# A decoder layer on eight cores: turning the first slot's Hadamard features by SBUF-to-SBUF transfers

**Profile.** One profiled execution on the slowest core, in us unless ns is written; L12 is line 12 of the kernel. 1 busy time (PEld: TensorE's weight loads), 2 busy tenths in 40 slices (PEclk: granted clock), 3 DMA queues, 4 the chain that ended last, 5 costly groups with the idle time before them and its releaser, 6 DMA issues.

```text
span 144.2 us, 3285 instructions; the slowest of 8 cores (141.7 to 144.2 us)
## 1 busy us (share of the span) xinstructions
PE 133.8 (93%) x1234; PEld 106.4 (74%) x1234; DVE 107.0 (74%) x218; ACT 101.4 (70%) x184; POOL 2.8 (2%) x10
## 2 busy tenths in 40 slices
PE   7849999999999999998999999989999999999940
PEld 7729888775757687966477385838999999899930
DVE  0337842089977997878779887899998879886871
ACT  4265623366988696868689878999898798588700
POOL 0000000000000000000000010002000000000011
PEclk9995999999999999999999999999999999999995
DMA  4999989999995000191000591002940000000012
GB/s 135 221 322 309 314 288 361 329 316 348 345 329 193 2 0 0 45 377 60 0 0 0 141 382 68 0 2 41 370 177 5 0 0 5 0 0 5 0 69 77
DMA packets 5054, 20.32 MB, mean 141 GB/s; under 512 B 816, under 2 KB 1072, under 8 KB 3376
## 3 DMA queue, kind: packets, MB, share of 16 engines
q1 hardware_dynamic: 5040, 20.12, 41.7%
HBM read 19.60 MB, written 0.52 MB: 140 GB/s over the span
## 4 chain that ended last, share of the span: by engine, by line
PE 81%; DMA 5%; DVE 4%; issue 3%; ACT 3%; SPq 1%; POOLq 0%; POOL 0%; ACTq 0%; DVEq 0%
PE banks L974 10%; PE banks L922 8%; PE banks L848 6%; PE banks L850 6%; PE banks L849 6%; PE banks L996 5%; PE banks L950 5%; PE banks L986 5%; PE banks L960 5%; PE banks L909 5%; DMA w_raw<-w_qk 5%; PE banks L932 4%; PE banks L912 3%; PE banks L890 2%; PE banks L886 2%
## 5 line engine op out<-in xcount | busy, mean ns | idle before, releaser
L510 ACT ACTIVATE exps<-banks,neg_max 128x512 f32<-128x512 f32 (+1 forms) x32 | 18.2, 580 | 7.8 <-DVE neg_max L680 7.8
L680 DVE TENSOR_REDUCE neg_max<-banks 128x2 f32<-128x1024 f32 (+1 forms) x16 | 14.7, 953 | 7.1 <-PE banks L912 7.1
L922 PE MATMUL banks<-ident,exps 128*128 128x128 f32 x96 | 13.4, 276 | 0.6 <-ACT exps L510 0.6
L848 PE MATMUL banks<-xT_lo,wqkv_hi 128*128 128x512 f32 (+1 forms) x32 | 12.1, 377 | 2.0 <-DVE wqkv_lo L590 2.0
L922 PEld LDWEIGHTS banks<-ident,exps 128*128 128x128 f32 x96 | 10.8, 140 | 3.2 <-issue 2.8
L590 DVE TENSOR_TENSOR wqkv_lo<-w_raw,wqkv_hi 128x512 fp32r<-128x512 f32 (+1 forms) x8 | 7.6, 957 | 6.4 <-ACT wqkv_hi L462 5.5
L850 PE MATMUL banks<-xT_hi,wqkv_hi 128*128 128x512 f32 (+1 forms) x32 | 11.0, 343 | 0.0
L849 PE MATMUL banks<-xT_hi,wqkv_lo 128*128 128x512 f32 (+1 forms) x32 | 10.9, 340 | 0.0
L996 PE MATMUL banks<-hadamards,y1T 128*128 128x128 f32 x64 | 8.5, 279 | 0.3 <-ACT y1T L564 0.3
L863 PE MATMUL banks<-ones 128*128 128x128 f32 x40 | 7.8, 372 | 1.1 <-DVE ones L597 1.1
L848 PEld LDWEIGHTS banks<-xT_lo,wqkv_hi 128*128 128x128 f32 x32 | 6.0, 189 | 3.6 <-DVE wqkv_lo L590 2.5
(11 more groups left out here) (144 smaller groups left out, 308.6 us busy)
## 6 DMA issues: line engine op xcount, KB each, us to landing
gate_raw<-gate SPq DMA_DIRECT2D x4, 1024.0 KB, 16.5
up_raw<-up SPq DMA_DIRECT2D x4, 1024.0 KB, 20.0
...
x_raw<-x_T SPq DMA_DIRECT2D x4, 256.0 KB, 8.3
w_raw<-w_v SPq DMA_DIRECT2D x4, 256.0 KB, 8.4
...
```

What stands on the lines that cost most here:

```text
L510: act.activation(exps[s][:, j, :], src[:, 0:Q if s == 0 else T], ACT.Exp, bias=neg_max[:, g, s, j:j + 1], accum_out=sums_of[:, g, s, j:j + ...
L680: dve.tensor_reduce(neg_max[:, g, s, j - 1:j + 1], every_bank[:, QUAD[j - 1]:QUAD[j] + 1, 0:Q if s == 0 else T], AX_X, ALU.max, negate=Tru ...
L848: pe.matmul(out, lhs[0], rhs[1], start=start, stop=False)
L922: ins = pe.transpose(out[:, at:at + P], exps[s][:, j, pos * P:(pos + 1) * P], ident[:])
```

**Starting point.**

- time, median of three runs: 146.57 us
- the profiled execution: time, span of its slowest core (core 4): 146.0 us, 144.2 us
- spans of the other seven cores: 141.7 to 142.6 us
- mean granted TensorE clock: core 4, the other cores: 0.978, 0.989 to 0.994
- busy on core 4: TensorE, VectorE, ScalarE: 133.8 us (93%), 107.0 us (74%), 101.4 us (70%)
- share of the chain that ended last: TensorE: 81%

**Task.**

```python
def act_quant(x):                     # per row
    scale = 128 / clip(max(abs(x), axis=-1), 1e-5)
    return clip(round(x * scale), -128, 127) / scale

def weight_quant(w):                  # one scale for the whole matrix
    scale = 1 / clip(mean(abs(w)), 1e-5)
    return clip(round(w * scale), -1, 1) / scale

def bitlinear(x, w):   return act_quant(x) @ weight_quant(w).T
def h_bitlinear(x, w): return act_quant(fwht(x)) @ weight_quant(w).T   # Walsh-Hadamard over 2048

def ffn(x):
    return h_bitlinear(silu(bitlinear(x, w_gate)) * bitlinear(x, w_up), w_down)

x = layernorm(x + causal_attention(x, w_qkv, w_o))
# energy = (ctx Wq + bq)(ctx Wk + bk)^T, and x @ softmax(energy)^T
x = layernorm(x + cross_attention(x, ctx, Wq, bq, Wk, bk))
x = layernorm(x + ffn(x))
```

**Patch.** For slot 0, `h1` multiplies the other way round (the Hadamard matrix is the stationary operand), so that its result has features on the partitions; its copy is plain, and 16 transfers from SBUF to SBUF, started by SyncE after all four copies, bring 8 partitions each to 128 partitions, in place of `t2`. Slot 1 keeps `t2`, with another column order of the copy. The Kronecker product of the 16-point matrix and the host's order of the rows of `w_down` change with it. The scales of the weights are taken from the mean itself and not from reciprocals of reciprocals, and the total over four columns is summed on TensorE. The list of steps and `DVE_TURNS` are new throughout; the three warm-up blocks have 10, 8 and 5 products, where they had 10, 5 and 5.

```diff
-WARM = (10, 5, 5)
+WARM = (10, 8, 5)
-    c[:, H16:H16 + P] = np.kron(hadamard(FT), np.eye(P // FT))
+    c[:, H16:H16 + P] = np.kron(np.eye(P // FT), hadamard(FT))
...
+    do(("scaled", 0, 3), at(S1, "gate", 1, 0), at(O0, "gate", 1, 1), ("silu", 0, 3), at(M0, "factor", 1))
+    do(("inner", 0, 2), ("inner", 0, 3), ("scaled", 1, 0), at(W0, "h1", 0, 1), ("silu", 1, 0), ("scaled", 1, 1))
+    do(at(M1, "up", 1, 0), ("inner", 1, 0), at(S0, "h1", 0, 2), ("silu", 1, 1), at(O1, "h1", 0, 3), ("abs", 2, 3))
+    do(at(S1, "up", 1, 1), ("inner", 1, 1), at(M0, "gate", 1, 2), at(S0, "gate", 1, 3), ("scaled", 1, 2))
+    do(at(O1, "h1", 1, 0), at(M0, "total", 2), at(O0, "up", 1, 2), ("scaled", 1, 3), at(W0, "up", 1, 3), ("scale", 2))
+    do(("t_round", 2, 0), ("t_clip", 2, 0), ("silu", 1, 2), ("silu", 1, 3), at(W1, "h2", 0, 0), ("inner", 1, 2))
+    do(("inner", 1, 3), ("t_round", 2, 2), ("t_round", 2, 1), at(M1, "h1", 1, 1), at(S0, "h1", 1, 2))
+    do(at(O1, "h1", 1, 3), ("t_clip", 2, 1), at(S1, "h2", 0, 1), at(S0, "h2", 0, 2), ("y_max", 0, 0), ("t_clip", 2, 2))
...
+            for n in range(NS):
+                wait_emptied(sp, ("h1", 0, n))
+            for n in range(NS):
+                for b in range(4 * n, 4 * n + 4):
+                    sp.dma_start(shuffled[:, b, :], y1[0][b * (P // FT):(b + 1) * (P // FT), :]).then_inc(shuffle_landed[n], 16)
...
-                    act.copy(y1[s][:].rearrange("p (b t j) -> p t b j", b=FT, t=FT)[:, 4 * n:4 * n + 4],
-                             src[:, :].rearrange("p (t b j) -> p t b j", t=4, b=FT)).then_inc(emptied[bank], 1)
+                    if s == 0:
+                        act.copy(y1[0][:, n * 512:(n + 1) * 512], src[:, :]).then_inc(emptied[bank], 1)
+                    else:
+                        act.copy(y1[1][:].rearrange("p (b j t) -> p t b j", b=FT, t=FT)[:, 4 * n:4 * n + 4],
+                                 src[:, :].rearrange("p (t b j) -> p t b j", t=4, b=FT)).then_inc(emptied[bank], 1)
...
-                    dve.tensor_reduce(m, ps[at][:, 0:4], AX_X, ALU.add).then_inc(emptied[at], 1)
+                    link(dve.tensor_scalar(m, ps[at][:, 0:1], 1.0 / (FF * D), Q_EPS, ALU.mult, ALU.max))
+                    dve.reciprocal(w_scale[:, k:k + 1], m).then_inc(scale_ready, 1)
+                    dve.tensor_scalar(mean_part[:, k:k + 1], ps[at][:, 0:1], 1.0 / (FF * D * QB), Q_EPS / QB,
+                                      ALU.mult, ALU.max).then_inc(emptied[at], 1)
...
-                    link(dve.tensor_scalar(c(1), c(1), QB, None, ALU.mult))
-                    link(dve.reciprocal(c(2), c(1)))
-                    link(dve.tensor_scalar(c(3), c(2), w_inv[:, 0:1], None, ALU.mult))
-                    dve.tensor_scalar(factor_diag[:, s, :], ident[:], c(3), None, ALU.mult).then_inc(factor_ready, 1)
+                    dve.tensor_scalar(factor_diag[:, s, :], ident[:], c(0), mean_part[:, 0:1], ALU.mult, ALU.mult).then_inc(factor_ready, 1)
...
-                    link(dve.tensor_scalar(c(6), c(6), QB, None, ALU.mult))
-                    link(dve.reciprocal(c(8), c(6)))
-                    link(dve.tensor_scalar(c(8), c(8), w_inv[:, 2:3], None, ALU.mult))
+                    link(dve.tensor_scalar(c(8), c(5), mean_part[:, 2:3], None, ALU.mult))
...
-                    for j in range(4):
-                        ins = pe.matmul(out[:, j * P:(j + 1) * P], innerT[:, n, j * P:(j + 1) * P], h128, start=True, stop=True)
+                    if s == 0:
+                        ins = pe.matmul(out[:, :], h128, innerT[:, n, :], start=True, stop=True)
+                    else:
+                        for j in range(4):
+                            ins = pe.matmul(out[:, j * P:(j + 1) * P], innerT[:, n, j * P:(j + 1) * P], h128, start=True, stop=True)
...
-                    wait_emptied(pe, ("t2", s, n))
+                    if s == 0:
+                        pe.wait_ge(shuffle_landed[n], 64)
+                    else:
+                        wait_emptied(pe, ("t2", s, n))
                     for j in range(4):
-                        ins = pe.matmul(out[:, j * P:(j + 1) * P], y1T[:, n % 2, j * P:(j + 1) * P], h16, start=True, stop=True)
+                        turned = shuffled[:, 4 * n + j, :] if s == 0 else y1T[:, n % 2, j * P:(j + 1) * P]
+                        ins = pe.matmul(out[:, j * P:(j + 1) * P], turned, h16, start=True, stop=True)
```

More of the change, by code:

```diff
@@ L126 @@
 CHOICE = ("abs", "t_round", "e_norm", "pt", "v", "aT", "x1T", "x2qT", "h1", "t2", "yT", "factor", "k_out", "q_out", "xproj")
-DVE_TURNS = {('aT', 0), ('aT', 1), ('aT', 3), ('abs', 0, 0), ('abs', 0, 1), ('e_norm', 0), ('e_norm', 1), ('e_norm', 2), ('e_norm', 3), ('factor', 1), ('h1', 0, 3), ('k_out', 1), ('k_out', 2), ('pt', 0, 0, 0), ('pt', 0, 1, 0), ('pt', 0, 1, 1), ('pt', 0, 1, 2), ('pt', 1, 1, 1), ('pt', 1, 1, 2), ('pt', 1, 1, 3), ('pt', 2, 0, 1), ('pt', 2, 1, 1), ('pt', 2, 1, 3), ('pt', 3, 0, 0), ('q_out', 2), ('q_out', 3), ('t2', 1, 2), ('t_round', 0, 0), ('t_round', 0, 1), ('t_round', 0, 3), ('t_round', 2, 0), ('t_round', 2, 2), ('v', 2), ('v', 3), ('x2qT', 0), ('xproj', 0), ('yT', 1, 0)}
+DVE_TURNS = {('aT', 0), ('aT', 1), ('aT', 2), ('abs', 0, 1), ('e_norm', 0), ('e_norm', 1), ('e_norm', 2), ('e_norm', 3), ('h1', 0, 0), ('h1', 0, 2), ('k_out', 0), ('k_out', 1), ('k_out', 3), ('pt', 0, 0, 1), ('pt', 0, 1, 0), ('pt', 0, 1, 1), ('pt', 0, 1, 2), ('pt', 0, 1, 3), ('pt', 1, 0, 0), ('pt', 1, 0, 1), ('pt', 1, 1, 2), ('pt', 1, 1, 3), ('pt', 2, 0, 0), ('pt', 2, 0, 1), ('pt', 2, 1, 3), ('pt', 3, 0, 0), ('q_out', 1), ('q_out', 2), ('q_out', 3), ('t_round', 0, 1), ('t_round', 0, 3), ('t_round', 2, 0), ('t_round', 2, 2), ('v', 0), ('v', 1), ('v', 2), ('v', 3), ('x1T', 1), ('x2qT', 0), ('xproj', 0), ('xproj', 1), ('yT', 0, 2), ('yT', 0, 3), ('yT', 1, 0)}
 def layer_steps():
@@ L169, in layer_steps @@
     do(at(S1, "v", 3, parts=4)[1:2], at(O0, "k", 0, parts=4)[1:2], at(O1, "q", 0, parts=4)[1:2], ("warm", 2))
[L170 to L218, removed]
@@ L219, in layer_steps @@
-    do(("y_round", 0, 0), at(W1, "h2", 1, 0), ("y_round", 0, 1), ("y_round", 0, 3), ("y_cast", 0, 0))
-    do(("y_round", 0, 2), at(S0, "t2", 1, 2), ("y_cast", 0, 1), at(M0, "h2", 1, 1), at(M1, "t2", 1, 3))
-    do(at(S0, "h2", 1, 2), at(O1, "yT", 0, 0), at(S1, "yT", 0, 1), ("y_max", 1, 0), ("y_max", 1, 1), ("y_cast", 0, 2))
-    do(at(W0, "h2", 1, 3), ("y_cast", 0, 3), ("y_max", 1, 2), ("y_max", 1, 3), at(O1, "yT", 0, 2), ("y_scale", 1))
-    do(at(O0, "yT", 0, 3), ("y_round", 1, 0), ("y_round", 1, 1), ("y_cast", 1, 0), ("y_cast", 1, 1))
@@ L224, in layer_steps @@
-    do(at(M1, "down", 0, 1, parts=4)[0:2], at(S1, "down", 0, 0, parts=4)[0:3], at(M1, "down", 0, 1, parts=4)[2:3])
-    do(at(O1, "yT", 1, 0), at(S1, "down", 0, 0, parts=4)[3:4], ("y_round", 1, 2), ("y_cast", 1, 2), ("y_round", 1, 3))
-    do(("y_cast", 1, 3), at(M1, "down", 0, 1, parts=4)[3:4], ("out", 0, 0), ("out", 0, 1), ("out", 1, 0))
-    do(at(S0, "yT", 1, 1), at(W1, "down", 1, 1, parts=4)[0:1], ("out_norm", 0), at(O1, "yT", 1, 2), at(M0, "yT", 1, 3))
-    do(("out", 1, 1), at(O0, "down", 1, 0, parts=4), ("out_norm", 1), at(W1, "down", 1, 1, parts=4)[1:4])
+    do(("x_split", 2), at(M1, "v", 1, parts=4)[2:3], ("wv_split", 2), ("w_split", 2), ("x_split", 3), ("wv_split", 3))
@@ new lines, in layer_steps @@
+    do(at(S1, "v", 3, parts=4)[2:3], ("w_split", 3), at(O0, "k", 0, parts=4)[2:3], at(M0, "v", 0, parts=4)[2:3])
+    do(at(S1, "v", 3, parts=4)[3:4], at(M1, "v", 1, parts=4)[3:4], ("masks",), at(O1, "q", 0, parts=4)[2:4])
+    do(at(M0, "v", 0, parts=4)[3:4], at(O0, "k", 0, parts=4)[3:4], ("k_out", 0), ("q_out", 0), at(S1, "q", 1))
+    do(at(W1, "ms", 0, 1, 1), ("q_out", 1), at(W0, "ms", 0, 1, 0), at(M0, "ms", 0, 1, 2), at(M1, "ms", 0, 1, 3))
+    do(at(O0, "k", 1), ("k_out", 1), at(W1, "pt", 0, 1, 1), ("abs", 0, 0), at(S1, "xproj", 1), at(W1, "ms", 0, 0, 1))
@@ new lines, in layer_steps @@
+    do(at(M0, "ms", 0, 0, 2), at(M1, "ms", 0, 0, 3), at(W0, "ms", 0, 0, 0), ("abs", 0, 1), at(O1, "pt", 0, 1, 0))
+    do(at(S1, "k", 3), ("k_out", 3), ("abs", 0, 2), at(W1, "xproj", 0), at(M0, "pt", 0, 0, 0), ("sums_inv", 0, 1))
+    do(at(S1, "pt", 0, 0, 1), ("abs", 0, 3), at(M1, "pt", 0, 1, 2), at(O0, "energy", 0), at(O1, "energy", 1))
+    do(("sums_inv", 0, 0), at(W1, "ms", 1, 0, 1), at(M1, "ms", 1, 0, 3), at(M0, "ms", 1, 0, 2), at(W0, "ms", 1, 0, 0))
+    do(at(S0, "v", 2, parts=4)[2:3], ("e_inv", 1), at(O0, "total", 0), ("scale", 0), at(S1, "energy", 2))
@@ new lines, in layer_steps @@
+    do(at(O1, "energy", 3), ("t_round", 0, 0), ("sums_inv", 1, 0), at(O0, "pt", 0, 1, 3), at(S0, "v", 2, parts=4)[3:4])
+    do(at(M1, "ms", 1, 1, 3), at(W1, "ms", 1, 1, 1), at(W0, "ms", 1, 1, 0), at(M0, "ms", 1, 1, 2), at(O1, "k", 2))
+    do(("k_out", 2), at(S1, "od", 0, 1), at(S0, "od", 0, 0), at(W1, "pt", 1, 1, 1), ("t_clip", 0, 0), ("e_inv", 2))
+    do(("e_norm", 2), ("e_norm", 1), ("t_round", 0, 1), ("t_round", 0, 2), ("sums_inv", 1, 1), at(O0, "q", 2))
```

(80 more changed lines are left out.)

**Estimate beforehand.** TensorE was taken to bound the kernel from about 104 us to 130 us. The sum was 146.57 - 1.76 (transposes) + 0.6 (warm-up) - 0.8 (dip and reshuffled middle) = 144.6 us, range 142.3 to 147.0 us.

**After the run.** Change in run time: +3.4%.

The changed kernel took 151.63 us, the median of six runs (150.44 to 153.42), against 146.58 us for the kernel before in the same measurement: a ratio of 1.0339, 95% interval 1.0294 to 1.0384. The kernel is slower by about 5 us. In the other five runs the slowest core had a span of 148.5 to 150.5 us, at a mean granted clock of 0.962 to 0.993.

What follows compares the result with a forecast made beforehand.

Steps and rivals of the forecast that it cites:

- the first quarter should land in time, and three more Hadamard groups cover the rest: Before slot 0's second Hadamard step: 5.4 us of TensorE work covers the first transfers' landing, from 2.1 us per 256 KB store.
- The other side that I named: 16 transfers land in four times 2.1 us, TensorE waits about 3 us, 148.4 us; slower by over 0.5% had chance 0.14.
- the scale chains lose some VectorE operations: Scale chains: some small VectorE operations go, most of them off the path; no time was given for it.
- 1.76 us of transposes: First slot, TensorE: four groups of transposes on the chain disappear, 0.88 + 0.44 + 0.44 = 1.76 us saved.
- The warm-up's three products: At the start: three more warm products cost about 0.6 us, unless TensorE waited there anyway.
- the 0.8 us that I guessed for the dip and the new order: Clock dip at 12.17 us (granted clock 0.64) perhaps avoided, plus the reshuffled middle: 0.8 us saved, a guess.

**Why the prediction was wrong.**

The main cause: TensorE waited 3.7 to 5.2 us for the SBUF-to-SBUF transfers, because SyncE issued 16 of them one after another, at a median of 0.758 us each (core 6). The first was issued at 110.0 us and the last at 122.8 us, 3.29 us before it landed. With eight transfers of 128 KB from 16 partitions each, and nothing else altered (slot 0's features then land in another order than the second Hadamard step needs, which changes the values and not the work), no wait was left and the kernel took 146.16 us, a ratio of 0.9996 to the kernel before in place of 1.0339; the difference, 0.0343 of 146.5 us, is 5.0 us, the whole loss.

- *"the first quarter should land in time, and three more Hadamard groups cover the rest": this step failed.* The transfers of slot 0's features, four for each quarter, were to land while TensorE had other work. I sized them all by the landing of one store of 256 KB, 2.1 us. A transfer of 64 KB did land a median of 2.4 us after its issue when it came from 16 partitions. The term that I left out is the issue: 16 x 0.758 us is 12.1 us, and with the gaps and the last landing 16 us from the first issue to the last data, against 5.4 us of TensorE work ahead of the first group and 2.7 us between the first and second. The first two quarters did land nearly in time; the third and fourth did not. The profile before held the price: on core 4 the same queue issued the first twelve loads at 0.38 to 0.74 us each, and I did not multiply one by 16.
- *Partitions and bytes.* With the same 16 transfers taken from 16 partitions each, an issue took 0.600 us and the kernel 148.02 us; with pieces four times as large on the same eight partitions, 0.685 us and 149.36 us. So about a fifth of the issue went with 16 partitions in place of eight, and the greater part is paid per transfer: 128 KB took 0.692 us where 64 KB took 0.600 us. What an issue is made of stays open. The Trainium skill, "DMA: Bandwidth & Descriptors", section "Why a DMA increments its semaphore by 16 and not by 1", says that a transfer runs on the largest number of engines up to 16 that divides the slowest dimension of both sides. By that rule 8 partitions give eight engines, and the trace agrees: while the transfers ran, the DMA share in stretches of 2 us was at most 0.45 in the changed kernel and 0.51 with the larger pieces, both from 8 partitions, and up to 0.71 from 16.
- *What initiating costs.* The Trainium skill, same page, section "Issuing engines are not separate DMA queues", calls the sequencer's time to initiate a DMA "usually small relative to the DMA itself". In this case the trace says otherwise: 0.60 us of issue beside 2.4 us to landing is not small once 16 issues stand in a row, and the measurement decides.
- *The other side that I named was the right mechanism, and too small.* I gave slow transfers a wait of about 3 us and 148.4 us; the wait was 3.7 to 5.2 us and the time 151.63 us. I also had them slow in landing, where it was the row of issues. I had no term for the clock: in the profiled execution, the longest of six, the granted clock of TensorE after the waits was 0.65 to 0.67 for about 10 us on the slowest core, a mix of the levels 2.4 and 1.2 GHz, and a group of 1.13 us took 2.05 us. How much of the median of 151.63 us this makes is not shown. The wait costs most of the loss without it: core 6, which kept its clock, had a span of 146.5 us, where seven of the eight cores of the kernel before had 141.7 to 142.6 us. With eight transfers the granted clock in that stretch was 1.00 on every core.
- *The sum over the weights was put at nothing.* I wrote that the scale chains lose some VectorE operations, and had no term for the total over four columns that moves to TensorE with it. It is formed three times, with eight records of TensorE in place of two, and the chain of waits has 0.79 us for each where it had 0.12 us. Here is the third, first in the kernel before (core 4), then in the one with eight transfers (core 2), where the transfers do not hide it:

```profile
112.17 0.12 PE banks L945 x2
...
111.62 0.79 PE banks L961 x8
```

That is 3 x 0.67 = 2.0 us of TensorE work, more than the 1.76 us of transposes that were taken off. No run takes it out by itself.
- *The gain did not reach the end.* The warm-up's three products cost 0.67 us where I counted 0.6 us. With the wait for the transfers removed, five of the eight cores had spans of 140.4 to 141.3 us, about 1 us below those of the kernel before (141.7 to 142.6 us). This looks like transposes less warm-up, 1.1 us, but by luck: with the sums over the weights TensorE has 0.9 us more of these three and not 1.1 us less, so about 2 us were saved elsewhere, which was not followed. The time follows the slowest core, with 143.7 us: its granted clock was still 0.83 between 10 and 20 us, and a load of weights came 1.0 us late. That dip was on one of the eight cores before and on one after. So the 0.8 us that I guessed for the dip and the new order did not come.
- *The new order alone does not make the loss.* It stands in the kernel with eight transfers too, which lost nothing. It is not free either: with transposes in place of the transfers the kernel took 149.25 us, 3.1 us above the kernel before, which has the same transposes. The sums over the weights (2.0 us), the warm-up (0.67 us) and waits for copies of the transposes (1.2 us, 0.3 us before) come to 3.6 us, so about half a microsecond was saved elsewhere. An exchange of two ScalarE steps that shortens the wait for a late load of weights gave 150.3 us; whether it has a share is not settled, as its interval and that of the changed kernel overlap.
